# A graph layer over 103,125 edges: three slots for gathered rows, and a second picked tile in every thirteenth group

**Profiler page.** How to read it: one execution, slowest core, us unless ns; L and a number is a source line. 1 busy time by engine, 2 the same in 40 slices (tenths; PEclk the granted TensorE clock), 3 DMA queues, 4 the chain that set the end, 5 groups by cost and what they waited for, 6 DMA issues and landing times.

```text
span 935.7 us, 30681 instructions
## 1 busy us (share of the span) xinstructions
PE 846.5 (90%) x12714; PEld 721.2 (77%) x12714; DVE 777.8 (83%) x1149; ACT 344.1 (37%) x421; POOL 690.1 (74%) x712
## 2 busy tenths in 40 slices
PE   4689999999999999999989999999989989989975
PEld 4568888888887777778778778778778878777754
DVE  7788888888888888879888878879888888888864
ACT  4533333333333333333333333333333333333333
POOL 4777777777777777777777777777777777777772
PEclk9899999999999999999999999999999999999997
DMA  5422222222222222222222222222222222222222
GB/s 161 115 67 66 66 66 65 66 68 67 66 66 68 68 68 67 69 66 68 65 69 66 70 66 67 67 69 67 67 67 67 68 69 65 68 66 70 64 55 71
DMA packets 66043, 65.93 MB, mean 70 GB/s; under 512 B 29735, under 2 KB 54300, under 8 KB 65870
## 3 DMA queue, kind: packets, MB, share of 16 engines
q0 software_dynamic: 22144, 45.40, 18.8%
q1 hardware_dynamic: 43172, 17.86, 6.9%
q10 hardware_dynamic: 554, 0.20, 0.1%
HBM read 60.13 MB, written 3.27 MB: 68 GB/s over the span
## 4 chain that ended last, share of the span: by engine, by line
POOL 71%; issue 23%; DVE 2%; PE 1%; DMA 1%; ACT 1%; ACTq 0%; DVEq 0%; POOLq 0%
POOL ring L304 71%; DVE norm L415 1%; DMA proj<-p_sb 0%; DVE stats L421 0%; DMA x_sb<-x 0%; PE ps L873 0%; ACT ps L405 0%; PE ps L839 0%; PE ps L718 0%; DMA ring<-proj,src_sb 0%; DVE norm L688 0%; DVE ps L693 0%; DVE mv L424 0%; DVE t_low L557 0%; ACT p_sb L354 0%
## 5 line engine op out<-in xcount | busy, mean ns | idle before, releaser
L304 POOL DMA_INDIRECT ring<-proj,src_sb x692 | 669.8, 968 | 213.3 <-issue 210.6
L743 PEld LDWEIGHTS ps<-p_parts,hot_t 128*128 128x128 bf16 x8550 | 489.0, 98 | 23.8 <-issue 1.0
L743 PE MATMUL ps<-p_parts,hot_t 128*128 128x128 bf16 x8550 | 498.1, 219 | 0.0
L754 PE MATMUL ps<-ring,ident 128*128 128x512 f32 x456 | 180.9, 520 | 56.0 <-DMA ring<-proj,src_sb 56.0
L481 DVE TENSOR_TENSOR hot_t<-ps,node_of 128x3200 bf16<-128x3200 int16 x113 | 206.1, 1824 | 3.8
L361 ACT ACTIVATE low_sb<-ps 128x896 f32<-128x896 f32 x114 | 104.6, 918 | 281.5 <-PE ps L754 281.5
L537 DVE TENSOR_TENSOR t_low<-ps,t_middle 128x896 bf16<-128x896 f32 x114 | 124.4, 1091 | 81.8 <-ACT t_middle L376 81.5
L754 PEld LDWEIGHTS ps<-ring,ident 128*128 128x128 f32 x456 | 78.4, 191 | 128.4 <-DMA ring<-proj,src_sb 63.7
L529 DVE TENSOR_TENSOR ps<-ps,low_sb 128x896 f32<-128x896 f32 x114 | 125.1, 1097 | 51.3 <-ACT low_sb L361 48.8
L372 ACT CAST t_high<-ps 128x896 bf16<-128x896 f32 x114 | 103.3, 906 | 143.9 <-DVE ps L529 139.1
L376 ACT CAST t_middle<-ps 128x896 bf16<-128x896 f32 x114 | 103.3, 906 | 133.0 <-DVE ps L533 133.0
(11 more groups left out here) (77 smaller groups left out, 336.5 us busy)
## 6 DMA issues: line engine op xcount, KB each, us to landing
ring<-proj,src_sb POOLq DMA_INDIRECT x692
e_raw<-edge_rows SPq DMA_DIRECT2D x116, 63.0 KB
src_all<-src_narrow SPq DMA_DIRECT2D x114, 32.0 KB
proj<-p_sb SPq DMA_DIRECT2D x5, 320.0 KB, 4.6
out<-norm SPq DMA_DIRECT2D x6, 256.0 KB
x_sb<-x SPq DMA_DIRECT2D x4, 320.0 KB, 4.5
w_raw<-w1b_rows SPq DMA_DIRECT2D x1, 441.0 KB
src_sb<-src_cols SPq DMA_DIRECT2D x1, 406.0 KB, 8.3
```

The lines of the kernel that those rows point to most:

```text
L304: nc.gpsimd.indirect_dma_start(ring[:, s, t, :], None, proj, bass.IndirectOffsetOnAxis(ap=src_sb[:, g * TPG + t:g * TPG + t + 1], axis=0)) ...
L743: last = nc.tensor.matmul(z_ps[s][:, t * F:(t + 1) * F], hot_t[:, k % HOTS, c, :], p_parts[:, c, part, :], start=False, stop=False)
L754: last = nc.tensor.matmul(z_ps[s][:, lo:hi], ident[:, :], rows[:, lo:hi], start=False, stop=True)
```

**Old kernel.**

- time, median of 3 (lowest to highest): 936.95 us (936.46 to 937.03)
- the profiled execution: 937.49 us, span 935.7 us
- PE, PEld busy: 846.5 us (90%), 721.2 us (77%)
- DVE busy: 777.8 us (83%)
- ACT busy: 344.1 us (37%)
- POOL busy: 690.1 us (74%)
- chain that ended last: POOL 71%, issue 23%, DVE 2%, PE 1%, DMA 1%, ACT 1%

**Task.**

```python
def reference(x, src, dst, edge_attr_3, W1, W2, b2):       # x (3125, 128), 103125 edges sorted by dst
    h = jnp.maximum(_layernorm(x, axis=-1), 0.0)
    m = jnp.concatenate([h[src], edge_attr_3], axis=1)      # (103125, 131)
    t = jax.nn.leaky_relu(m @ W1.T, negative_slope=0.01)    # (103125, 128)
    s = jax.ops.segment_sum(t, dst, num_segments=3125)
    deg = jax.ops.segment_sum(jnp.ones(...), dst, num_segments=3125)
    h_N = s / jnp.maximum(deg, 1.0)[:, None]
    return x + jax.nn.relu(jnp.concatenate([h, h_N], axis=1) @ W2.T + b2)
```

**Modification.** The ring of gathered rows gets a third slot, with a semaphore of its own, so GpSimd may gather for group g when g-3 has been added. `TWICE` was empty and now holds the groups 14, 27, 40, 53, 66, 79, 92 and 105: in each of them two tiles are picked and five gathered. All counts (picks, slots of `hot_t`, rows of the source list, semaphore targets) follow from these two constants.

```diff
-RING = 2
+RING = 3
 ...
-TWICE = ()
+TWICE = tuple(range(14, LATE - 6, 13))


 def picked_tiles(g):
     if g >= LATE:
         return 0
     return 2 if g in TWICE else 1
```

**Predicted.** GpSimd set the pace before. Per thirteen groups 5 us of build and pick cancel 4.9 us of recovery; some 8 us of lateness by group 27, less 3 won back behind 105, net about 6 us slower: 943 us, range 932 to 951.

**Effect.** The kernel now needs 1.1% more time.

The changed kernel takes 947.22 us (943.76 to 949.59) against 936.99 us: a ratio of 1.0112, 95% interval 1.0092 to 1.0131, so it is 10.2 us slower. The profiled execution has a span of 946.2 us and a granted TensorE clock of 0.978 on average.

The account below looks back on a forecast made before the run.

Parts of the forecast that it names:

- act in series: Double groups: the second build stands in series ahead of the second pick, which waits for VectorE's parts; net about 6 us slower.
- some 8 us of lateness by group 27: Groups up to 26 also carry a tile's own product on TensorE and recover little, so some 8 us of lateness stand.
- forecast to cancel: Per thirteen groups, 5 us of build and pick that show against 4.9 us of recovery, so the gathers' gain is never reached.
- 2.0 us of build: VectorE, each double group: second one-hot build with the copy ahead of it, about 2.0 us, all of which shows.
- 3 us of pick that shows: TensorE, each double group: of 4.1 us added by the second pick, about 1.2 us hides and 3 us show.
- 4.9 us of recovery: VectorE's slack of 0.38 us a group, regained over thirteen groups: 13 x 0.38 = 4.9 us.
- VectorE's own pace: VectorE without its 0.38 us wait per group for the low part: 7.22 us a group.
- GpSimd's mean pace: GpSimd before the change, gathers issued back to back, 6 to a group: 7.60 us a group.
- forecast to win back 3 us: The eight groups behind 105 win back 3 us of the lateness.
- the averages fit: Over thirteen groups TensorE's 94.6 us and VectorE's 95.9 fit under GpSimd's 97.5, but the engines alternate, so costs still show.
- GpSimd alone could end 10 us earlier: Eight groups each drop one gather of about 1.27 us, so GpSimd by itself could end 10 us earlier.
- keeps GpSimd from stalling and adds no work: The ring's third slot: it only keeps GpSimd from stalling and adds no work.

**Why the time rose as forecast, and by more.**

Each of the eight changed groups has a second pick (75 matmuls on TensorE, in place of one gather of GpSimd) and, ahead of it, a second build (the one-hot matrix for that pick, on VectorE). They are called double groups here.

**Main cause: in each of the eight double groups the second build on VectorE and the second pick on TensorE act in series, and nothing regains that in the first 27 groups.** The forecast said this and gave 6 us; 10.2 were measured (947.22 against 936.99 us). Measured by the start of VectorE's first operation of a group, the changed kernel lost 10.95 us from group 5 to 27, lost 2.84 from 27 to 105 and won back 4.23 from 105 to 113. With double groups only from 40 on the kernel took 937.88 us (ratio 1.0013), with only 14 and 27 it took 942.60 us (1.0059), with all eight 947.22 us (1.0112).

**Groups 14 and 27, forecast at some 8 us of lateness by group 27, cost 10.95.** Up to group 27 a group takes 7.71 us with or without the change: TensorE also makes a tile's own product there and, before the change, was busy for all of the 160 us from 100 to 260 us. That is its pace, so each extra thing stays. The build made the next step 9.34 us (+1.63, TensorE stood for 1.53 us) and the pick made its step 11.55 (+3.84), twice. That is the mis-sized term: the forecast took 8 us for the two, about 4 us for each, and each cost 5.5.

**The later six, forecast to cancel, cost 2.8 us up to group 105.** The forecast had 2.0 us of build and 3 us of pick that shows, against 4.9 us of recovery in thirteen groups. Measured: the build 2.19 us (9.32 against 7.13), the pick 2.98 (10.11 against 7.13) where the clock held, together 5.2. At four of six a dip of TensorE's granted clock to 0.50 (1.2 GHz) for 3.4 us, behind a wait of 2.41 us for VectorE's parts, added 1.5 to 1.6 us more. The forecast had no term for it. VectorE's own pace was 7.13 us and not 7.22, which helped, and GpSimd's mean pace before was 7.58 and not 7.60, which did not. Without the four dips (6.3 us) these steps would add up to 3.4 us less than before. That the kernel would then end that much earlier is not shown: with double groups only from 40 on there was no dip, and the stretch still took 3.2 us more than before, as TensorE still waited for gathered rows (24.4 us in 31 waits between 80 and 900 us).

**The eight groups behind 105, forecast to win back 3 us, won back 4.23.** They ran at 7.13 us for the most part, where before the bound was GpSimd.

**The two halves share one recovery.** The late six alone add 0.13%, the early two alone 0.59%, all eight 1.12%. After 14 and 27 alone, VectorE ran without a wait, at 7.14 us a group, up to group 46 and caught up with GpSimd; with double groups behind, that time is already spent on them.

**Neither half of a double group is the cause alone.** With the pick cut to one matmul and the build kept the kernel took 935.27 us (0.9977). With all the picks kept and the build cut short, which took off only 1.0 of its 2.2 us a time, it took 942.09 us (1.0051). So without the picks 1.35 points go, more than the whole rise of 1.12%, and without half of the build 0.6 go: the picks are the larger part. That these add to more than the whole fits the shared recovery; it was not tested apart.

**That the averages fit was forecast not to matter, and did not.** By the forecast's sums, 94.6 us of TensorE and 95.9 us of VectorE stayed under GpSimd's 97.5 us for thirteen groups. From one later double group to the next the chain took 97.9 us without a dip and 99.4 to 99.5 with one, 98.95 on average (593.70/6), against 98.5 before (590.86/6). The 97.5 us was low too: 77 gathers at the changed kernel's pace of 1.291 us are 99.4 us.

**What the forecast had wrong in kind: GpSimd's pace is not a constant.** It held that GpSimd alone could end 10 us earlier. In the changed kernel it could not: from group 31 to 113 GpSimd took 627.3 us for 486 gathers, before 621.9 us for 492, with 0.9 us of waits for a slot. It did not set the time there, as TensorE never waited for gathered rows from 270 to 850 us, but it had little to give. GpSimd's gathers from 270 to 850 us, before and then changed (ns min/median/max, first and last start us):

```profile
L304 POOL DMA_INDIRECT ring<-proj,src_sb x459: 940/944/1397, 270.2 to 849.8; - x153
```

```profile
L304 POOL DMA_INDIRECT ring<-proj,src_sb x450: 939/945/1339, 269.6 to 849.2; - x150
```

That is one every 1.266 us before (579.6/458) and one every 1.291 us after (579.6/449), 2% more, while only two of those gathers waited for a slot. The median stays; some have become longer: 52 took over 1.0 us before and 106 in the changed kernel. They lie beside one operation of VectorE, the one-hot matrix of the group's destinations, whose two inputs are both in SBUF, or right behind such a gather. VectorE, then GpSimd, changed kernel:

```profile
508.26 0.62 DVE L509 TENSOR_TENSOR hot<-dst_n,columns 128x448 bf16<-128x448 int16 x1
```

```profile
507.12 0.94 POOL L304 DMA_INDIRECT ring<-proj,src_sb  x1 [0.30 <-issue]
508.37 1.32 POOL L304 DMA_INDIRECT ring<-proj,src_sb  x1 [0.30 <-issue]
510.00 1.04 POOL L304 DMA_INDIRECT ring<-proj,src_sb  x1 [0.30 <-issue]
511.34 0.94 POOL L304 DMA_INDIRECT ring<-proj,src_sb  x1 [0.31 <-issue]
```

Averaged from 270 to 850 us, a gather that overlaps this operation takes 1.13 us and another 0.95 in the changed kernel; before, 1.02 and 0.95. Every such gather over 1.0 us also lies beside VectorE's next operation and a cast of ScalarE; gathers beside one of those two but not beside the one-hot took 0.94 us (76 in the changed kernel). The link to this operation is read from where they lie; no run took the operation away. Nor is it shown why there are more long gathers when VectorE runs at its own pace; that its operations then fall differently against the gathers is a guess. The Trainium skill, page "SBUF — State Buffer", section "Who interferes with whom", says that a VectorE instruction with two SBUF inputs contends with a GpSimd instruction that reads SBUF. The trace agrees in direction: the gathers read their row numbers from SBUF, and they took 0.18 us more on average beside this operation. With the pick cut to one matmul the slower gathers ate most of the gain: the gathers left out behind group 27 were worth 7.6 us, and GpSimd gained 0.8 us.

**The third slot: "keeps GpSimd from stalling and adds no work" was right but for a small cost, and it matters only with the double groups.** Alone it gave 938.59 us (1.0015, interval 1.0005 to 1.0026). Taken back with the eight double groups kept, the kernel took 959.87 us (1.0245), 1.33 points or 12.5 us more than with it: from 270 to 850 us GpSimd waited 11.7 us for a slot, and TensorE waited for gathered rows again.

**What to carry to other kernels.**

Moving work from the bound engine to others that have room on average pays only if the lump fits the slack of the chain between them at that place: here 2.2 us of VectorE stood in series ahead of a pick of 4.35 us on TensorE, of which 3 us showed, against 0.45 us regained a group. Look at the steps from group to group stretch by stretch, since the same lump cost 0.5 us a time net from group 40 on and 5.5 us a time where TensorE had no gap. And when the forecast frees an engine, ask whether its own pace holds once the others no longer wait for it.

**What the runs showed that was not expected.**

- GpSimd's gathers came every 1.266 us while VectorE waited for them and every 1.291 us when VectorE ran at its own pace, with a median of 944 and 945 ns.
- A wait of 2.41 us of TensorE was followed by 3.4 us at half of the full clock at four of six double groups, and the step was 1.5 to 1.6 us longer there. The length of the wait does not tell: behind two of the six there was no dip, and before the change a dip followed waits of 1.83, 2.06 and 2.08 us for gathered rows. With a wait of 1.39 us ahead of group 40 (the build cut short) the step was 10.11 us.
- The changed kernel's four times fall as the mean granted clock rises: 949.59 us at 0.974, 947.99 at 0.978, 946.45 at 0.979 and 943.76 at 0.983. That the number of dips makes this spread was not tested; 24 executions of the kernel before, which ran beside the experiments, spread over 4.4 us (934.16 to 938.59) as well.
